# Relative attention: the row maxima turned ahead of the first scores, the delayed product first in its tile, the last product behind the weighing

## The chip, the cores and the metric

The kernel runs on one core of one Trainium2 chip. The metric is the device time of one execution in microseconds (us); a kernel's time is the median of several runs. The engines are TensorE (PE: matmuls; PEld is its weight load), VectorE (DVE), ScalarE (ACT), GpSimd (POOL) and SyncE (SP, which issues most DMAs). Each works its own queue in order and waits on semaphores for the others.

## The reference

The program has two layers. Each modulates a normalised input, runs an attention or mixer, and then a feed-forward part. The change touches only the attention of the second layer, for 2 sequences of 1024 tokens with 16 heads of 8 channels:

```
content = q k^T / sqrt(8)                       # per head, 1024 x 1024
offsets = clip(j - i, -128, 128) + 128          # 257 values
rp      = q Wr^T + br                           # per head, 1024 x 257
pos     = rp gathered along offsets             # relative position term
attn    = softmax(content + pos)
out     = attn v
```

The rest (a mixer of two state-space layers, a routed attention, a layer of eight experts) is the same in both kernels.

## The kernel before, in words

`relative_attention` works through the 2 x 16 = 32 heads one after the other ("head" below: one sequence and one of its heads, `g` in the code). The 1024 rows of a head are 8 tiles of 128 (`t` or `k`, 0 to 7). Work on one head is spread over five passes of the loop, so that in pass `g` different heads are in different steps:

- **Relative products** of head g+4 (`relative`, line 1482): q of tile k times the table, 128 x 257, into PSUM bank 7. ScalarE copies each to SBUF (`copy_rel`, line 1609), and since all share bank 7, product k+1 waits until the copy of product k has ended. When four copies are there, SyncE stores them to HBM (`store_rel`, 1352) and loads them back skewed as a band around the diagonal (`load_band`, 1363). GpSimd trims the band (1443 to 1448).
- **First scores** of head g+2 (`first_scores`, 1504): q times k for one tile of queries, 128 x 1024, into a pair of banks. VectorE takes the row maxima, with the band (`maxima`, 1665 to 1671). When a head's 8 tiles are done it splits the maxima into three bf16 parts (`split_max`).
- **Turning of the maxima** of head g+1 (`turn_max`, 1513): one transpose on TensorE into bank 7. ScalarE copies the turned row (`copy_max`, 1615) and SyncE loads it into the stacked q (`load_max`, 1367), so that the second scores come out with the maximum already subtracted. `TURN_AT = 2` names the tile in which this is done.
- **Second scores** of head g (`second_scores`, 1528), transposed, 128 x 1024 into a pair of banks, and the band added by two or three transposes (1533). ScalarE takes the exponential of a tile (1631).
- **Weighing** (`weigh`, 1544): after every odd tile the exponentials of two tiles times v, with a column of ones for the sum, into bank 6. At the end of a head ScalarE copies bank 6 (1646), TensorE turns it (`turn_out`, 1551) and VectorE divides (`normalise`).

First and second scores take turns in three pairs of banks (`order`, `pair_of`): a use waits until the use three before it has been read, by VectorE for first scores, by the exponential for second scores. So first scores t wait for exponential t, and second scores t+1 for the maxima of tile t-2.

The order of each engine's queue is written out by hand in the functions `body` of the engines. In a pass TensorE issues, tile by tile, second scores t+1, first scores t, relative product t, and after odd tiles the weighing. In tile 2 the turning stands in place of relative product 2, which comes in tile 3, behind second scores 4 and ahead of first scores 3. ScalarE's order is exponential t+1, then the copy of product t; in tile 2 the copy of the maxima, in tile 3 the copies of products 2 and 3. `live(n)` says whether head g+n exists; relative products are issued in passes 0 to 27. Product k of head g+4 waits for the copy of product k-1 (`rel_copied`), and product 2 also for the copy of the maxima (`n_copied`), because that has been in bank 7.

Of the kernel before, what the change touches and what calls it, by code (L numbers as in the profile page):

```python
# [705 lines left out]
NT_B = SEQ // P  # L706
# [408 lines left out]
NG = NB * H1  # L1115
# [135 lines left out]
def relative_attention(nc, core, T, A, dram, v, wstack, oacc):  # L1251
# [9 lines left out]
    with ExitStack() as st:  # L1261
# [6 lines left out]
        TURN_AT = 2  # L1268
# [36 lines left out]
        def rel_bank(g, k):  # L1305

            return 2 + k % 4 if g < 2 else 7
# [13 lines left out]
        def pair_of(kind, g, t):  # L1321

            return 2 * (turn_of[kind, g, t] % 3)

        def stages(body):

            for g in range(NG):
                body(g, g % 4, lambda k: g + k < NG)
# [139 lines left out]
        def _(pe):  # L1468
            ident = T["ident"]

            def relative(g, k):

                if k == 0:
                    pe.wait_ge(q_loaded[g % 3], 16 * NP3 * (g // 3 + 1))
                if k == TURN_AT and g >= 4:
                    pe.wait_ge(n_copied, g - 2)
                n = NT_B * g + k
                if g >= 2:
                    pe.wait_ge(rel_copied, n + 1)
                elif n >= 4:  # L1480
                    pe.wait_ge(rel_copied, n - 2)
                pe.matmul(ps[:, rel_bank(g, k), 0:NREL], stack[Q_][0:KPOS, g % NQ, k * P:(k + 1) * P], wstack[0:KPOS, :], start=True, stop=True)\  # L1482
                  .then_inc(rel_ready, 1)
# [7 lines left out]
            def first_scores(g, t):  # L1491

                if t == 0:
                    pe.wait_ge(keys_loaded[g % NSL], 16 * 2 * NP3 * (g // NSL + 1))
                pair_free(FIRST, g, t)
                bank = pair_of(FIRST, g, t)
                edge = (t + 1) * P
                for c in range(2):
                    lo, hi = c * CH, (c + 1) * CH
                    cut = min(max(edge, lo), hi)  # L1500
                    first = True
                    for a, x0, x1 in ((KL_, lo, cut), (KR_, cut, hi)):
                        if x1 > x0:
                            mm = pe.matmul(ps[:, bank + c, x0 - lo:x1 - lo], stack[Q_][0:KPOS, g % NQ, t * P:(t + 1) * P],  # L1504
                                           stack[a][0:KPOS, g % NSL, x0:x1], start=first, stop=False, skip_group_check=True)
                            first = False
                mm.then_inc(s1_ready, 1)

            def turn_max(g, relatives):

                pe.wait_ge(dstep, 6 * g + 6)
                pe.wait_ge(rel_copied, relatives + 1)
                pe.transpose(ps[0:NP3 * NT_B, 7, 0:P // 2].bitcast(BF16), nparts[:, :], T["ident_bf"][:, :])\
                  .then_inc(n_turned, 1)

            def second_scores(g, t, s4):

                if t == 0:
                    pe.wait_ge(n_loaded, 16 * g + 16)
                pair_free(SECOND, g, t)  # L1520
                bank = pair_of(SECOND, g, t)
                for c in range(2):
                    lo, hi = c * CH, (c + 1) * CH
                    cut = min(max(t * P, lo), hi)
                    first = True
                    for a, x0, x1 in ((KR_, lo, cut), (KL_, cut, hi)):
                        if x1 > x0:
                            pe.matmul(ps[:, bank + c, x0 - lo:x1 - lo], stack[a][0:KALL, s4, t * P:(t + 1) * P],  # L1528
                                      stack[Q_][0:KALL, g % NQ, x0:x1], start=first, stop=False, skip_group_check=True)
                            first = False  # L1530
                for i in range(max(t - 1, 0), min(t + 2, NT_B)):
                    blk = t - i + 1
                    mm = pe.matmul(ps[:, bank + i // 4, (i % 4) * P:(i % 4 + 1) * P], band[:, s4, i, blk * P:(blk + 1) * P],  # L1533
                                   ident[:, :], start=False, stop=False, is_transpose=True, skip_group_check=True)
                mm.then_inc(s2_ready, 1)

            def weigh(g, t, s2):

                if t == 0:
                    pe.wait_ge(v_placed, g + 1)  # L1540
                    pe.wait_ge(normed, g + 1)
                for c in range(2):
                    own = VW * (2 * (t % 2) + c)
                    mm = pe.matmul(ps[own:own + VW, 6, :], vhead[:, s2, t, :], probT[:, t % NPB, c * CH:(c + 1) * CH],  # L1544
                                   start=(t < 2), stop=(t >= NT_B - 2))
                mm.then_inc(weighed, 1)

            def turn_out(g):
                pe.wait_ge(out_copied, g + 1)
                for j in range(CH // P):  # L1550
                    mm = pe.matmul(ps[:, 6, j * P:j * P + 2 * VW], outT[:, j * P:(j + 1) * P], fold[:, :], start=True, stop=True)
                mm.then_inc(o_turned, 1)
# [21 lines left out]
            def body(g, q, live):  # L1574

                def next_relative(k):
                    if live(4):
                        relative(g + 4, k)

                for t in range(NT_B):  # L1580
                    if t < NT_B - 1:
                        second_scores(g, t + 1, q)
                    if t == TURN_AT + 1:
                        next_relative(TURN_AT)
                    if live(2):
                        first_scores(g + 2, t)
                    if t != TURN_AT:
                        next_relative(t)
                    elif live(1):
                        turn_max(g + 1, NT_B * (g + 4) + TURN_AT if live(4) else NT_B * NG)  # L1590
                    if t % 2:
                        pe.wait_ge(expd, NT_B * g + t + 1)
                        weigh(g, t - 1, q % 2)
                        weigh(g, t, q % 2)
                if live(1):
                    second_scores(g + 1, 0, (q + 1) % NSL)
                turn_out(g)

            stages(body)

        @block.scalar
        def _(act):
            act.sem_inc(rel_copied, 1)

            def copy_rel(g, k, s2):
                act.wait_ge(rel_ready, NT_B * g + k + 1)
                if k % HALF == 0:
                    act.wait_ge(band_ready, 2 * g + 1 + k // HALF)
                act.activation(rel[:, s2, k, :], ps[:, rel_bank(g, k), 0:NREL], ACT.Copy).then_inc(rel_copied, 1)  # L1609

            def copy_max(g):
                act.wait_ge(n_turned, g + 1)
                if g:
                    act.wait_ge(n_loaded, 16 * g)
                act.activation(nrow[:, :], ps[0:NP3 * NT_B, 7, 0:P // 2].bitcast(BF16), ACT.Copy).then_inc(n_copied, 1)

            for g in range(2):
                for k in range(NT_B):
                    copy_rel(g, k, g)
            for k in range(NT_B):  # L1620
                copy_rel(2, k, 0)
            copy_max(0)
            for k in range(NT_B):
                copy_rel(3, k, 1)

            def exponentials(g, t):
                act.wait_ge(s2_ready, NT_B * g + t + 1)
                if NT_B * g + t >= NPB:
                    act.wait_ge(weighed, NT_B * g + t + 1 - NPB)
                bank = pair_of(SECOND, g, t)  # L1630
                act.activation(probT[:, t % NPB, :].rearrange("p (c t) -> p c t", t=CH), ps[:, bank:bank + 2, :], ACT.Exp)\  # L1631
                   .then_inc(expd, 1)

            exponentials(0, 0)

            def body(g, q, live):
                for t in range(NT_B):
                    if t < NT_B - 1:
                        exponentials(g, t + 1)
                    if live(1) and t == TURN_AT:  # L1640
                        copy_max(g + 1)
                    if live(4) and t != TURN_AT:
                        for k in ((TURN_AT, t) if t == TURN_AT + 1 else (t,)):
                            copy_rel(g + 4, k, q % 2)
                act.wait_ge(weighed, NT_B * g + NT_B)
                act.activation(outT[:, :], ps[:, 6, :], ACT.Copy).then_inc(out_copied, 1)
                if live(1):
                    exponentials(g + 1, 0)

            stages(body)  # L1650

        @block.vector
# [494 lines left out]
```

## Time and profile before

| | |
|---|---|
| time, median of 3 runs | 1773.35 us (1771.22 to 1776.15) |
| profiled execution | 1773.23 us, its span 1771.5 us |
| busy, share of the span | PE 1435.0 us (81%), DVE 1149.8 (65%), ACT 935.5 (53%), POOL 609.5 (34%) |
| granted TensorE clock, mean | 0.91 of full speed |
| DMA | 190.77 MB, mean 108 GB/s |

The span runs from the first to the last instruction. An engine is busy while one of its instructions runs; waiting, branches and issuing DMAs don't count. In a timeline, a row gives the start and the length of an instruction in us, its engine and line, the operation, what it writes and reads, and in brackets how long the engine had been idle before and what ended that. A start is counted from the start of the span. An ending of a matmul is modelled; starts are more reliable. In a row of windows, the stretch is followed by its length, then busy time and number of instructions of PE, PEld, DVE, ACT and POOL, the granted clock as a share of full speed, the DMA engines' busy share and GB/s. The relative attention's passes lie between about 995 and 1554 us.

### The profile page before, as it was taken

Reading aid. Unit: us, or ns where it says so; the run is one execution under the profiler, and the core shown is the slowest. Engines: PE = TensorE matmul, PEld = TensorE weight load, DVE = VectorE, ACT = ScalarE, POOL = GpSimd, SP = SyncE. Lnnn points to the kernel's source line nnn. Section 1 sums busy time; section 2 is a strip of 40 time slices with the busy share of each in tenths; the row PEclk is TensorE's granted clock in tenths of the full one; section 3 lists DMA queues with packets and bytes.
Section 4 is the critical chain, followed back from the end, with each engine's and each line's share of the span. In section 5 each row is a group of like instructions: output and inputs, shape, how many; then the busy total and the mean of one; then the engine's idle time right before and its main releaser. Section 6 shows DMA issues by size and latency. Waiting matters only on the chain. (4 is left out here: it accounts for less than half of the span.)

```text
span 1771.5 us, 23769 instructions
## 1 busy us (share of the span) xinstructions
PE 1435.0 (81%) x7915; PEld 784.0 (44%) x7916; DVE 1149.8 (65%) x1917; ACT 935.5 (53%) x1664; POOL 609.5 (34%) x518
## 2 busy tenths in 40 slices
PE   7829889738888669999883799999999999964993
PEld 6314444414444435555551344444444444451442
DVE  2699998679999545555453766677677777340221
ACT  2557776367777334544443466666666666521120
POOL 1268885049887020000022333332333333003003
PEclk8859999868999889999975699999999999976997
DMA  1035552025554010000015655555555555032011
GB/s 55 4 123 187 189 189 74 15 75 178 188 182 141 1 28 1 1 1 1 1 41 187 211 172 180 173 179 172 178 175 175 177 171 160 2 122 89 21 31 55
DMA packets 121582, 190.77 MB, mean 108 GB/s; under 512 B 15869, under 2 KB 92643, under 8 KB 121342
## 3 DMA queue, kind: packets, MB, share of 16 engines
q1 hardware_dynamic: 119821, 185.68, 32.9%
q0 software_dynamic: 1648, 3.68, 0.8%
q8 instruction: 61, 1.00, 0.3%
q14 instruction: 52, 0.42, 0.1%
HBM read 145.06 MB, written 43.81 MB: 107 GB/s over the span
## 5 line engine op out<-in xcount | busy, mean ns | idle before, releaser
L1631 ACT ACTIVATE l_probT<-ps 128x1024 f32<-128x1024 f32 x256 | 261.7, 1024 | 158.6 <-PE ps L1533 154.8
L396 POOL TENSOR_TENSOR m_flat<-m_du,m_brow 128x1024 f32<-128x1024 f32 x128 | 306.8, 2407 | 58.4 <-DVE m_hs L673 43.6
L673 DVE TENSOR_TENSOR_SCAN m_hs<-ps,m_flat 128x1024 f32<-128x1024 f32 x128 | 291.0, 2275 | 0.0
L1665 DVE TENSOR_REDUCE l_seen<-ps 128x1 f32<-128x128 f32 (+2 forms) x192 | 119.5, 623 | 128.0 <-PE ps L1504 127.8
L1443 POOL TENSOR_TENSOR l_band<-l_band,l_rel 128x512 f32<-128x512 f32 x64 | 67.1, 1049 | 372.8 <-DMA l_band<-rel_rows 372.8
L568 ACT ACTIVATE ps<-m_delta,m_rate 128x1024 f32<-128x1024 f32 x128 | 143.3, 1120 | 78.8 <-DVE m_hs L673 78.4
L460 PE MATMUL ps<-ident,m_hs 128*128 128x128 f32 x512 | 85.4, 291 | 93.5 <-DVE m_hs L673 90.9
L578 ACT ACTIVATE m_turned<-ps,m_c_cols 128x128 f32<-128x128 f32 x512 | 144.5, 363 | 13.5 <-PE ps L460 13.1
L1667 DVE TENSOR_REDUCE l_seen<-ps 128x1 f32<-128x768 f32 (+2 forms) x192 | 118.5, 617 | 43.3 <-POOL l_band L1448 27.2
L472 PE MATMUL ps<-m_work,ident 128*128 128x512 f32 x256 | 145.2, 650 | 0.0
L1544 PE MATMUL ps<-l_probT,l_vhead 128*32 128x512 f32 x1024 | 137.2, 608 | 4.5 <-ACT l_probT L1631 4.5
L1671 DVE CUSTOM_DVE_ANT_0 l_junk<-ps,l_band 128x384 f32<-128x384 f32 (+1 forms) x256 | 131.6, 514 | 0.0
L1609 ACT ACTIVATE l_rel<-ps 128x257 f32<-128x257 f32 x256 | 96.1, 383 | 54.5 <-PE ps L1482 40.6
L1504 PE MATMUL ps<-l_kl,l_qs 75*128 75x512 bf16 (+3 forms) x384 | 108.8, 339 | 16.4 <-DMA l_kr<-qk_parts 16.0
L1533 PE MATMUL ps<-ident,l_band 128*128 128x128 f32 x704 | 120.2, 274 | 0.0
L1096 DVE TENSOR_REDUCE a_nmax<-ps 128x1 f32<-128x1024 f32 x64 | 75.4, 1219 | 68.2 <-PE ps L969 68.2
L1482 PE MATMUL ps<-wstack,l_qs 75*128 75x257 bf16 x256 | 72.8, 293 | 54.4 <-ACT l_rel L1609 40.3
L460 PEld LDWEIGHTS ps<-ident,m_hs 128*128 128x128 f32 x512 | 56.5, 144 | 121.9 <-issue 63.4
L1528 PE MATMUL ps<-l_qs,l_kl 78*128 78x512 bf16 (+3 forms) x384 | 105.5, 329 | 1.7 <-DMA l_qs<-l_nrow 1.7
L1533 PEld LDWEIGHTS ps<-ident,l_band 128*128 128x128 f32 x704 | 90.8, 142 | 25.8 <-issue 1.0
L999 ACT ACTIVATE a_probT<-ps 128x512 f32<-128x512 f32 x64 | 38.2, 597 | 120.6 <-PE ps L901 120.6
L475 PEld LDWEIGHTS ps<-ident,m_turned 128*128 128x128 f32 x512 | 64.9, 143 | 68.7 <-issue 67.6
(269 smaller groups left out, 2593.6 us busy)
## 6 DMA issues: line engine op xcount, KB each, us to landing
m_brow<-b_rows SPq DMA_DIRECT2D x128, 512.0 KB, 4.4
l_band<-rel_rows SPq DMA_DIRECT2D x64, 768.0 KB, 5.9
rel_rows<-l_rel SPq DMA_DIRECT2D x64, 514.0 KB, 4.2
qk_parts<-p_part SPq DMA_DIRECT2D x9, 512.0 KB, 2.7
l_qs<-qk_parts SPq DMA_DIRECT2D x96, 48.0 KB
l_kl<-qk_parts SPq DMA_DIRECT2D x96, 48.0 KB
l_kr<-qk_parts SPq DMA_DIRECT2D x96, 48.0 KB
e_w<-in_w SPq DMA_DIRECT2D x8, 512.0 KB, 8.6
```

The source lines that it names most:

```text
L396: pool.tensor_tensor(drive[:, g % RING, :], du[:, m, b * SEQ:(b + 1) * SEQ], brow[:, g % RING, :], ALU.mult)\
L460: mm = pe.transpose(ps[:, HT, k * P:(k + 1) * P], hs[:, g % 3, CH + k * P:CH + (k + 1) * P], T["ident"][:, :])
L472: pe.matmul(ps[:, 0, :], T["ident"][:, :], prod[:, g % RING, :], start=False, stop=False, skip_group_check=True)
L568: act.activation(ps[:, pair:pair + 2, :], delta[:, m, b * SEQ:(b + 1) * SEQ].rearrange("p (a t) -> p a t", a=2), ACT.Exp, scale=rate[:, m, ...
L578: ins = act.activation(turned[:, g % 2, k * P:(k + 1) * P], ps[:, HT, k * P:(k + 1) * P], ACT.Copy, scale=c_cols[:, b, k, n:n + 1])
L673: dve.tensor_tensor_scan(hs[:, g % 3, :], ps[:, pair:pair + 2, :].rearrange("p a t -> p (a t)"), drive[:, g % RING, :], 0.0, ALU.mult, ALU ...
L1533: mm = pe.matmul(ps[:, bank + i // 4, (i % 4) * P:(i % 4 + 1) * P], band[:, s4, i, blk * P:(blk + 1) * P], ident[:, :], start=False, stop= ...
L1544: mm = pe.matmul(ps[own:own + VW, 6, :], vhead[:, s2, t, :], probT[:, t % NPB, c * CH:(c + 1) * CH], start=(t < 2), stop=(t >= NT_B - 2))
L1631: act.activation(probT[:, t % NPB, :].rearrange("p (c t) -> p c t", t=CH), ps[:, bank:bank + 2, :], ACT.Exp)\
L1665: dve.tensor_reduce(seen[:, 1, t:t + 1], s1[:, 0:lo], AX.X, ALU.max)
L1667: dve.tensor_reduce(seen[:, 2, t:t + 1], s1[:, hi:SEQ], AX.X, ALU.max)
L1671: dve.tensor_tensor_reduce(junk[:, 0:hi - lo], s1[:, lo:hi], band[:, s4, t, off:off + hi - lo], 1.0, LOWEST, ALU.add, ALU.max, seen[:, 0, ...
```

## The change

Three instructions of each pass change their places, in TensorE's queue and in ScalarE's; no instruction is added or removed.

- The turning of the maxima goes from behind first scores 2 to ahead of them, and its copy on ScalarE from behind exponential 3 to ahead of it.
- Relative product 2, delayed into tile 3, goes from behind second scores 4 to ahead of them, and its copy from behind exponential 4 to ahead of it.
- Relative product 7 goes from ahead of the weighing of tiles 6 and 7 to behind it, and its copy from ahead of the copy of the output to behind it.

```diff
                 for t in range(NT_B):
+                    if t == TURN_AT + 1:
+                        next_relative(TURN_AT)
                     if t < NT_B - 1:
                         second_scores(g, t + 1, q)
-                    if t == TURN_AT + 1:
-                        next_relative(TURN_AT)
+                    if t == TURN_AT and live(1):
+                        turn_max(g + 1, NT_B * (g + 4) + TURN_AT if live(4) else NT_B * NG)
                     if live(2):
                         first_scores(g + 2, t)
-                    if t != TURN_AT:
+                    if t not in (TURN_AT, NT_B - 1):
                         next_relative(t)
-                    elif live(1):
-                        turn_max(g + 1, NT_B * (g + 4) + TURN_AT if live(4) else NT_B * NG)
                     if t % 2:
                         pe.wait_ge(expd, NT_B * g + t + 1)
                         weigh(g, t - 1, q % 2)
                         weigh(g, t, q % 2)
+                next_relative(NT_B - 1)
                 if live(1):
                     second_scores(g + 1, 0, (q + 1) % NSL)
                 turn_out(g)
...
                 for t in range(NT_B):
+                    if live(1) and t == TURN_AT:
+                        copy_max(g + 1)
+                    if live(4) and t == TURN_AT + 1:
+                        copy_rel(g + 4, TURN_AT, q % 2)
                     if t < NT_B - 1:
                         exponentials(g, t + 1)
-                    if live(1) and t == TURN_AT:
-                        copy_max(g + 1)
-                    if live(4) and t != TURN_AT:
-                        for k in ((TURN_AT, t) if t == TURN_AT + 1 else (t,)):
-                            copy_rel(g + 4, k, q % 2)
+                    if live(4) and t not in (TURN_AT, NT_B - 1):
+                        copy_rel(g + 4, t, q % 2)
                 act.wait_ge(weighed, NT_B * g + NT_B)
                 act.activation(outT[:, :], ps[:, 6, :], ACT.Copy).then_inc(out_copied, 1)
+                if live(4):
+                    copy_rel(g + 4, NT_B - 1, q % 2)
                 if live(1):
                     exponentials(g + 1, 0)
```

## Rows read from the trace of the kernel before

**Rows 1.** Windows: output copy of head 0 to that of head 27.
```profile
1016.71:1492.91 476.20, 442.04 (x3106) 228.96 (x3105) 335.67 (x1000) 306.82 (x487) 160.25 (x189) 1.00 0.57 176
```
**Rows 2.** Waits of TensorE, 1000 to 1500 us: total us, times, longest us.
```profile
PE ps L1482 <- ACT l_rel L1609: 35.3, 56, 0.8
```
**Rows 3.** Timeline of one head, TensorE, from the transposes of second scores 3.
```profile
1163.47 0.49 PE L1533 MATMUL ps<-ident,l_band 128*128 128x128 f32 x3
...
1164.34 0.23 PE L1513 MATMUL ps<-ident_bf,l_nparts 128*24 128x128 bf16 x1
...
1164.49 0.39 PE L1528 MATMUL ps<-l_qs,l_kr 78*128 78x512 bf16 x1
...
1164.94 0.49 PE L1533 MATMUL ps<-ident,l_band 128*128 128x128 f32 x3
...
1165.27 0.27 PE L1482 MATMUL ps<-wstack,l_qs 75*128 75x257 bf16 x1
...
1165.38 0.38 PE L1504 MATMUL ps<-l_kl,l_qs 75*128 75x512 bf16 x1
...
1166.82 0.28 PE L1482 MATMUL ps<-wstack,l_qs 75*128 75x257 bf16 x1 [0.85 <-ACT l_rel L1609]
...
1168.03 0.45 PE L1528 MATMUL ps<-l_qs,l_kr 78*128 78x512 bf16 x2
```
**Rows 4.** The same stretch of the timeline: ScalarE, and VectorE's last of tile 2.
```profile
1164.01 1.02 ACT L1631 ACTIVATE l_probT<-ps 128x1024 f32<-128x1024 f32 x1 [1.11 <-PE ps L1533]
...
1164.93 0.25 ACT L1615 ACTIVATE l_nrow<-ps 24x128 bf16<-24x128 bf16 x1
...
1165.72 0.08 DVE L1671 DVE_READ_ACCUMULATOR2_ANT l_seen<- 128x1 f32 x1
...
1166.39 0.38 ACT L1609 ACTIVATE l_rel<-ps 128x257 f32<-128x257 f32 x1
```
**Rows 5.** Timeline of the end of that head, TensorE and ScalarE.
```profile
1172.62 1.02 ACT L1631 ACTIVATE l_probT<-ps 128x1024 f32<-128x1024 f32 x1 [1.00 <-PE ps L1533]
...
1173.98 0.28 PE L1482 MATMUL ps<-wstack,l_qs 75*128 75x257 bf16 x1 [0.41 <-ACT l_rel L1609]
...
1174.19 1.07 PE L1544 MATMUL ps<-l_probT,l_vhead 128*32 128x512 f32 x8
...
1175.63 0.38 PE L1533 MATMUL ps<-ident,l_band 128*128 128x128 f32 x2
...
1176.00 0.97 PEld L1551 LDWEIGHTS ps<-l_fold,l_outT 128*128 128x128 f32 x8 [0.22 <-ACT l_outT L1646]
...
1177.91 1.02 ACT L1631 ACTIVATE l_probT<-ps 128x1024 f32<-128x1024 f32 x1 [0.83 <-PE ps L1533]
```
**Rows 6.** Timeline of head 28 (no relative products): exponential 7 and the weighing.
```profile
1506.44 1.02 ACT L1631 ACTIVATE l_probT<-ps 128x1024 f32<-128x1024 f32 x1 [1.26 <-PE ps L1533]
...
1507.51 1.07 PE L1544 MATMUL ps<-l_probT,l_vhead 128*32 128x512 f32 x8 [0.25 <-ACT l_probT L1631]
```
**Rows 7.** Timeline of head 30 (no first scores, no relative products): turning and copy.
```profile
1529.37 0.49 PE L1533 MATMUL ps<-ident,l_band 128*128 128x128 f32 x3
...
1529.80 0.23 PE L1513 MATMUL ps<-ident_bf,l_nparts 128*24 128x128 bf16 x1
...
1530.82 0.25 ACT L1615 ACTIVATE l_nrow<-ps 24x128 bf16<-24x128 bf16 x1
...
1530.98 1.00 ACT L1631 ACTIVATE l_probT<-ps 128x1024 f32<-128x1024 f32 x1
```
**Rows 8.** SyncE's queue in a steady head and at the start; TensorE's wait there.
```profile
1157.08 0.36 SPq L1352 DMA_DIRECT2D rel_rows<-l_rel  x1
...
1162.31 2.14 SPq L1336 DMA_DIRECT2D l_qs<-qk_parts  x3
...
988.14 0.77 SPq L1367 DMA_DIRECT2D l_qs<-l_nrow  x1
...
995.87 1.03 PE L1528 MATMUL ps<-l_qs,l_kl 78*128 78x512 bf16 x2 [1.67 <-DMA l_qs<-l_nrow]
```

## The prediction, made before the changed kernel ran

> **What bounds the kernel now.** Only the 32 heads of the relative attention are touched, so the rest of the span moves as a block. I read first the busy times of that stretch, then the table of waits for TensorE, then the order of instructions of one head, and last the heads that issue no relative products.
>
> In the stretch from the transposed output of head 0 to that of head 27, 476.20 us for 27 heads or 17.64 us each, TensorE is busy 442.04 us (93%), VectorE 335.67 (70%), ScalarE 306.82 (64%), the DMA engines 57%, and TensorE's granted clock is 1.00, its 2.4 GHz level [rows 1]. So TensorE's own queue sets the length of a head, and the question is where it stands still. The table of waits has one line for it: a relative product waits for ScalarE's copy of the one before, 56 times, 35.3 us [rows 2]. Relative products share PSUM bank 7 and alternate with their copies. Two per head follow too closely: product 3, with 0.85 us idle [rows 3], and product 7, with 0.41 [rows 5]; (0.85 + 0.41) x 28 heads = 35.3. "Idle" begins at a matmul's modelled end, and a TensorE that streamed on would start the next one earlier. The two products of 512 columns of second scores 4 take 0.45 (1164.49 to 1164.94). First scores 3 have as many columns, start at 1165.38, and product 3 follows at 1166.82: of these 1.44 us, 0.99 are standing still. That, not 0.85, is the first wait.
>
> **The change, first part: turning and product 2.** Nothing is added or removed: the same products, copies and DMAs run in another order. I follow one head in the trace's absolute times.
> - In tile 2 the turning moves from behind first scores 2 to behind the band transposes of second scores 3, which start at 1163.47 [rows 3]. Head 30, which has no first scores to issue, already runs in that order: band transposes 1529.37, turning 1529.80, 0.43 apart [rows 7]. So the turning starts at 1163.90 instead of 1164.34, and first scores 2 0.15 behind it (the spacing 1164.34 to 1164.49), at 1164.05.
> - ScalarE takes the copy of the maxima (0.25) before exponential 3. The turning lasts 0.23 and ScalarE starts about 0.05 behind its releaser (transposes 1163.47 + 0.49 = 1163.96, exponential 1164.01) [rows 3, 4]: copy at 1164.18 to 1164.43. What follows it on ScalarE comes 0.16 later (1530.82 to 1530.98, [rows 7]): exponential 3 at 1164.34 instead of 1164.01, to 1165.36. The cost behind this copy between two exponentials is not shown in this very place; the bounds are 0.16 and the copy's whole 0.25, and I take 0.16, because it is that same copy ahead of an exponential; 0.25 would put first scores 3 0.09 later, 2.5 us in all.
> - Product 2 comes when first scores 2 have streamed, 1164.05 + 0.45 = 1164.50. It also needs the copy of the maxima: 1164.43 + 0.05 = 1164.48. Covered, by 0.02.
> - Second scores 4 follow 0.11 behind it (1165.27 to 1165.38), at 1164.61, their transposes 0.45 later at 1165.06, first scores 3 0.33 later at 1165.39 (1164.94 to 1165.27). First scores 3 need the banks that exponential 3 reads: 1165.36 + 0.05 = 1165.41. So 1165.41, practically where it was; the earlier product 2 fills what would be lost.
> - Product 3 is ready at 1165.41 + 0.45 = 1165.86. It waits for the copy of product 2, which ScalarE takes 0.92 behind exponential 3 (1164.01 to 1164.93): 1165.26, 0.38 long [rows 4], so 1165.69 with the 0.05. The wait is gone, with 0.17 to spare.
> - Product 3 to second scores 5 takes 1.21 (1166.82 to 1168.03): 1167.07 instead of 1168.03. **0.96 us per head.** Is anything late then? Second scores 5 need the maximum of tile 2, read out at 1165.80 on VectorE [rows 4]; first scores 2 now start 0.33 behind the transposes of 1163.47, at 1163.80, and then 0.25 later, so the maximum at 1166.05, 1.0 before it is needed.
>
> A rule of the Trainium skill speaks against this part: Perfetto Trace Analysis, section Optimizing Tensor Performance, asks that independent groups of matmuls rotate through PSUM banks so that emptying one overlaps the next. Turning, product 2 and product 3 all use bank 7, and the wait of rows 3 is what the rule describes. By it the wait would only move to product 2; by the rows above first scores 2 cover it by 0.02.
>
> **Second part: product 7 behind the weighing.** Up to first scores 7 the head keeps its spacing, 0.96 earlier. Now the weighing of tiles 6 and 7 stands there, and it needs exponential 7 alone: 1172.62 - 0.96 = 1171.66, 1.02 long [rows 5], 1172.68 + 0.05 = 1172.73. The 0.05 is that of head 28, where the exponential ends at 1507.46 and the weighing starts at 1507.51 [rows 6]. Before it started at 1174.19: 1.46 earlier, of which **0.50 us** come from this part. Behind the weighing comes product 7, 0.11 on TensorE. Its cover: the two transposes of the next second scores 0 start at 1175.63 and take about 0.22, and turning the output waits until 1176.00 for ScalarE's copy [rows 5], 0.15 of standing still. Uncovered it would cost 0.11. The copy of product 7 moves on ScalarE between that output copy and exponential 0 and can delay the latter by up to 0.38; before exponential 1 ScalarE stands idle 0.83 [rows 5], so that is taken up.
>
> **Sum.** 0.96 + 0.50 = 1.46 us for each of 28 heads (0 to 27): 40.9. Heads 28 to 30 have no relative products, and there the turning still delays exponential 3 by 0.33: between 0 and 1.0 together. I take 0.7, because in head 30 the weighing follows that exponential directly, and in 28 and 29 first scores hide part. 40.2 off the profiled execution's 1773.23 (span 1771.5) gives **1733.0 us**; the median of the runs is 1773.35, so the same forecast holds for them.
>
> Bounds: if product 2, first scores 3 and product 7 each lose 0.1 of covers that are 0.02, 0 and 0.04 wide, 28 x 0.3 = 8.4 come back: 1741. If also the standing still before turning the output went, and all of the 0.99, a head would gain 1.7: 1726.
>
> **The rivals.**
> - *The wait moves to product 2.* If first scores 2 hide nothing of turning and copy, 0.23 + 0.05 + 0.25 + 0.05 = 0.58 return per head: gain 0.88 x 28 - 0.7 = 23.9, 1749. For it: a cover of 0.02. Against: 0.60 lie between turning and product 2. Chance 0.06. (This is where the Trainium skill's rule above would end.)
> - *Only the first part pays*: the weighing finds something else late at the old time, so 0.96 x 28 - 0.7 = 26.2, 1747. Against: head 28 runs this order with nothing else late. Chance 0.05.
> - *The order does nothing*, because another wait ends as late in each head: 1773. Against: no second line in the table of waits. Chance 0.03.
> - *Slower: the row of maxima arrives late.* Product 7's copy starts SyncE's chain: store, six key loads, a band load, query loads, and only then the load of the maxima, which the next head's second scores 0 need. From the store (1157.08) to the end of the query loads (1162.31 + 2.14) are 7.37 us [rows 8]. Product 7's copy now ends 0.38 behind the output copy, that is by 1176.00 - 1.46 - 0.05 + 0.38 = 1174.87, 0.2 later than the store that follows it shows (1157.08 + 17.64 = 1174.72), so the load starts by 1182.3. It is needed behind the next head's weighing and product 7, 1174.19 + 17.64 - 2 x 1.46 + 1.07 + 0.11 = 1190.1. That leaves 7.8 us. The only time the trace shows TensorE waiting for it, 988.14 to 995.87 is 7.7, behind two band loads at once. It decides from 7.8; beyond 7.8 + 1.46 = 9.3 the kernel is slower, at 9.8 by 0.5 x 28 = 14: 1787. Against: in a steady head one band load is ahead, not two. Chance 0.04.
>
> **How the numbers follow.** My forecast has 0.82. About 0.3%, 5.3 us, can be told from no change. Faster: 0.82 + 0.06 + 0.05, less a little for a mixture, 0.92; same 0.04; slower 0.04. The range 1727 to 1744 holds the forecast with its bounds, and leaves out the rivals.
>
> **What would show it.** Right: the line of waits for relative products is gone; output copies 16.2 us apart; product 3 directly behind first scores 3; the weighing of tiles 6 and 7 released by the exponential, with a few tenths idle; exponential 3 0.3 later within its head. Wrong: TensorE waiting for the copy of the maxima at product 2, for exponential 3 at first scores 3 by more than 0.1, or for the load of the maxima's row.

## The result, and the profile after

The kernel got faster, by a little more than half of what was forecast: 1749.74 us (1746.60 to 1754.23, four runs) against 1772.28 for the kernel before, a ratio of 0.9872 [0.984, 0.9905]. The forecast was 1733.0, the range 1727 to 1744; the time lies 5.7 above its end. The profiled execution took 1746.8 us with a span of 1745.1.

First the same stretch as in [rows 1], output copy of head 0 to that of head 27 (columns as there), and the one line of waits of TensorE's matmuls from 1000 to 1460 us (total us, times, longest us), which answers to [rows 2]:

```profile
1017.30:1468.30 451.00, 437.51 (x3107) 228.97 (x3106) 326.93 (x1000) 299.77 (x486) 157.81 (x187) 0.99 0.60 185
```
```profile
PE ps L1528 <- DMA l_qs<-l_nrow: 9.7, 14, 1.7
```

The line of waits for relative products is gone; in its place TensorE waits for the row of maxima, the place that the rival on the slower side had named. The stretch shrank by 25.20 us (0.93 per head, to a mean of 16.70) where 27 x 1.46 = 39.4 were forecast. The start of head 0 is 0.6 later and the rest of the kernel 1.8 shorter: -25.2 + 0.6 - 1.8 = -26.4, the difference of the spans (1771.5 - 1745.1).

The distances of the output copies say more than their mean. Twelve of the 27 heads (the first six among them) take 16.13 to 16.15, which is the forecast (17.64 - 1.46 = 16.18). Fourteen take 16.3 to 17.3, and one 22.76. Over 27 x 16.135 these are 15.4 us too many, 6.6 of them in that one head. So the order does within a head what was forecast, and most heads are then held up by something else.

One head in which little is held up (16.51 long), TensorE, its weight loads (PEld) and ScalarE, beside [rows 3 to 5]. The copy in the first row is that of the product 7 ahead of it:

```profile
1148.26 0.38 ACT L1610 ACTIVATE l_rel<-ps 128x257 f32<-128x257 f32 x1
...
1153.89 0.49 PE L1533 MATMUL ps<-ident,l_band 128*128 128x128 f32 x3
...
1154.32 0.23 PE L1513 MATMUL ps<-ident_bf,l_nparts 128*24 128x128 bf16 x1
...
1154.58 0.27 ACT L1616 ACTIVATE l_nrow<-ps 24x128 bf16<-24x128 bf16 x1 [1.27 <-PE ps L1513]
...
1154.75 1.00 ACT L1632 ACTIVATE l_probT<-ps 128x1024 f32<-128x1024 f32 x1
...
1154.92 0.27 PE L1482 MATMUL ps<-wstack,l_qs 75*128 75x257 bf16 x1
...
1155.81 0.39 PE L1504 MATMUL ps<-l_kl,l_qs 75*128 75x512 bf16 x1
...
1156.25 0.27 PE L1482 MATMUL ps<-wstack,l_qs 75*128 75x257 bf16 x1
...
1157.45 0.45 PE L1528 MATMUL ps<-l_qs,l_kr 78*128 78x512 bf16 x2
...
1162.04 1.02 ACT L1632 ACTIVATE l_probT<-ps 128x1024 f32<-128x1024 f32 x1 [1.00 <-PE ps L1533]
...
1163.12 0.16 PEld L1544 LDWEIGHTS ps<-l_probT,l_vhead 128*32 128x32 f32 x8 [0.63 <-ACT l_probT L1632]
...
1164.11 0.28 PE L1482 MATMUL ps<-wstack,l_qs 75*128 75x257 bf16 x1
...
1164.50 0.11 PEld L1528 LDWEIGHTS ps<-l_qs,l_kl 78*128 78x128 bf16 x2 [0.30 <-DMA l_qs<-l_nrow]
```

Step by step against the forecast: turning 0.43 behind the transposes (0.43), exponential 3 behind the copy by 0.17 (0.16), product 3 at 2.36 behind the transposes (2.39; before 3.35), without a wait; the weighing 1.08 behind exponential 7 (1.07); product 7 behind it, at 1164.11. Only the last line was not forecast: 0.30 for the row.

Now SyncE's queue, first two band loads of the kernel before that belong beside [rows 8], then that stretch after the change (the length is that of the issue):

```profile
1154.54 0.37 SPq L1363 DMA_DIRECT2D l_band<-rel_rows  x1
...
1161.89 0.37 SPq L1363 DMA_DIRECT2D l_band<-rel_rows  x1
```

```profile
1149.76 0.37 SPq L1363 DMA_DIRECT2D l_band<-rel_rows  x1
1150.22 0.46 SPq L1352 DMA_DIRECT2D rel_rows<-l_rel  x1
1150.73 2.25 SPq L1343 DMA_DIRECT2D l_kl<-qk_parts  x3
1153.02 2.10 SPq L1343 DMA_DIRECT2D l_kr<-qk_parts  x3
1157.25 0.36 SPq L1363 DMA_DIRECT2D l_band<-rel_rows  x1
1157.66 2.14 SPq L1336 DMA_DIRECT2D l_qs<-qk_parts  x3
1159.85 0.73 SPq L1367 DMA_DIRECT2D l_qs<-l_nrow  x1
1160.68 0.37 SPq L1352 DMA_DIRECT2D rel_rows<-l_rel  x1
1165.99 0.37 SPq L1363 DMA_DIRECT2D l_band<-rel_rows  x1
```

From the store at 1150.22 to the load of the maxima at 1159.85 are 9.63 us, where [rows 8] gave 7.37 to the end of the query loads. The store stands 0.46 behind a band load, and the next band load, which may go only when that store has landed, comes 7.0 later; issuing the store and the key loads fills 4.9 of that, and then SyncE waits. Before, the store came 2.5 behind the band load (1154.54 to 1157.08), and the next band load 4.8 later, directly behind the key loads. From band load to band load of the same half this pass of SyncE takes 16.23 (1149.76 to 1165.99), more than the 16.13 of a head that nothing holds up. The waits of SyncE's queue, first before (1000 to 1500 us), then after (1000 to 1460):

```profile
SPq L1363 <- DMA rel_rows<-l_rel: 113.9, 31, 5.2
SPq L1352 <- ACT l_rel L1609: 106.1, 56, 3.2
SPq L1367 <- ACT l_nrow L1615: 17.2, 23, 2.8
```
```profile
SPq L1363 <- DMA rel_rows<-l_rel: 185.7, 50, 6.5
SPq L1352 <- ACT l_rel L1610: 14.4, 15, 3.8
SPq L1343 <- PE ps L1533: 2.5, 5, 0.8
SPq L1367 <- ACT l_nrow L1616: 0.4, 1, 0.4
```

If waiting for an engine is called SyncE's slack, and waiting for a landing is not, then, divided by the heads in the stretch (500 / 17.64 = 28.3 and 460 / 16.70 = 27.5), SyncE had 4.35 us of slack per head before and has 0.63 now, though a head became only 0.93 shorter; the waits for landings grew from 4.0 to 6.75. The median from issue to landing (columns: transfer, issues, size, us):

```profile
rel_rows<-l_rel SPq DMA_DIRECT2D x64, 514.0 KB, 4.2
```
```profile
rel_rows<-l_rel SPq DMA_DIRECT2D x64, 514.0 KB, 6.4
```

The first is before, the second after. That is the reading that the experiments were to test: a store issued right behind a band load of 768 KB in the same queue lands later, so that the chain band load, store, landing, band load is now as long as a head or longer.

The same two traces, parted by half and counted from the band load ahead, say more (medians of the heads from 1020 to 1440 us). The second half's store is issued 3.0 behind its band load before and 0.46 after, yet it lands 6.94 and 7.43 behind it, in both kernels some 2 us after that band load has landed (2.1 and 1.9). For the first half's store, with query loads and row in between, it is 9.70 and 9.21. So an earlier store brings no earlier landing, and the 4.35 above was mostly not slack: the two stretches from band load to landing add up to 16.64 in either kernel. They left 1.0 of a head of 17.64; the gain was 0.93. The heads of 16.13 live on a lead of SyncE: it issues the load of maxima 7.2 ahead of the output copy of head 0, but only 3.2 to 5.1 ahead at heads 6 to 19. During the head of 22.76 the lead grew back to 9.4, and the five heads behind it take 16.13 again.

Last the head of 22.76: the wait and, in steps of 5 us, what followed it (columns as in the first fence; the granted clock is the third figure from the end).

```profile
1333.10 0.60 PE L1528 MATMUL ps<-l_qs,l_kl 78*128 78x512 bf16 x2 [1.71 <-DMA l_qs<-l_nrow]
```
```profile
1330.00:1335.00 5.00, 3.19 (x20) 1.97 (x20) 4.33 (x12) 2.23 (x5) 2.87 (x3) 0.88 0.39 133
1335.00:1340.00 5.00, 5.00 (x22) 3.49 (x22) 1.79 (x6) 1.78 (x3) 0.00 (x0) 0.50 0.77 252
1340.00:1345.00 5.00, 5.00 (x24) 1.64 (x21) 1.43 (x4) 1.71 (x4) 3.05 (x4) 0.60 0.56 178
1345.00:1350.00 5.00, 5.00 (x40) 2.70 (x42) 3.88 (x13) 3.86 (x7) 2.74 (x3) 1.00 0.53 185
```

The row came 1.71 late, TensorE stood still, and by the 0.88 and the 0.60 of these rows its granted clock lay at 0.50, its 1.2 GHz level, from some 1333.8 to 1344.0. The missing shares of the clock, (0.12 + 0.50 + 0.40) x 5 = 5.1, and the wait make 6.8, about the 6.6 that this head is too long.

### The profile page after: what moved, and what is told of

It is laid out like the page before. It is cut to its first block and busy times, and to the rows that moved or that the text cites. A ratio compares the mean times of both kernels' runs of the same rounds, so it can differ in the third digit from the quotient of the medians.

```text
span 1745.1 us, 23769 instructions
## 1 busy us (share of the span) xinstructions
PE 1427.8 (82%) x7915; PEld 783.3 (45%) x7916; DVE 1141.4 (65%) x1917; ACT 928.2 (53%) x1664; POOL 608.8 (35%) x518
```

## The experiments

These names occur in the expectations. Theory A: only the place of the load of maxima in SyncE's order makes the row late. Theory A2: SyncE's in-order queue as a whole has become as long as a head. Theory B: the same bytes in a shorter head make every transfer late, whatever the order. Theory C: TensorE's clock falls by itself in the denser queue. For the later runs, theory D: the smaller rest comes from VectorE and GpSimd standing in each other's way; and its rival E: it comes from transfers. All waits below are read from 1000 to 1460 us.

Changes of SyncE's order are shown against its loop in the changed kernel, in short form (the `if` lines as comments, the counts of stores and a wait for second scores left out):

```
store_rel(g + 3, 1); load_keys(g + 3); load_band(g + 3, 1)   # if live(3)
load_q(g + 5)                                                # if live(5)
load_max(g + 1)                                              # if live(1)
store_rel(g + 4, 0); load_band(g + 4, 0)                     # if live(4)
```

**The two parts by themselves.** The first keeps turning and product 2 in the new order and puts product 7 back, with its copy on ScalarE (TensorE's part is shown):

```
-                    if t not in (TURN_AT, NT_B - 1):
+                    if t != TURN_AT:
                         next_relative(t)
...
-                next_relative(NT_B - 1)
```

> The first part of the change alone: turning ahead of first scores 2 and product 2 first in tile 3, product 7 as before, SyncE's order as before. By the terms of the prediction a head takes 17.63 - 0.96 = 16.67, and 26 us are gained: 1747. Theory A: SyncE's sum of 16.3 to 17.3 is close to that, so some heads are late and the time is 1747 to 1753. If the first part were worth less than forecast in heads without a wait for the row, they would be longer than 16.75.

Measured 1747.42 (1741.93 to 1748.35), ratio 0.9866 [0.9846, 0.9887]. In the trace, which is of the fastest execution, 25 of the 27 heads take 16.63. The term of the first part is 17.64 - 16.63 = 1.01 (forecast 0.96), and product 7 still has its wait:

```profile
PE ps L1482 <- ACT l_rel L1609: 11.2, 27, 0.4
```

The other kernel leaves turning and product 2 as before and moves product 7 alone, with its copy; here against the kernel before, TensorE's part:

```
-                    if t != TURN_AT:
+                    if t not in (TURN_AT, NT_B - 1):
                         next_relative(t)
...
+                next_relative(NT_B - 1)
                 if live(1):
                     second_scores(g + 1, 0, (q + 1) % NSL)
```

> The second part of the change alone: product 7 and its copy behind the weighing and the output copy, the rest as before. By the prediction's term 0.50 us per head: heads of 17.13, 28 x 0.5 = 14 us, 1758 (1756 to 1761). Theory A2: 17.13 is above SyncE's 16.4 to 17, so the term shows in full, but a few heads may be late. Theory B says the same. If the term were wrong in itself (0 to 0.2), 1766 to 1772.

Measured 1757.30 (1756.29 to 1760.02), ratio 0.9907 [0.9886, 0.9929]; every head takes 17.13 to 17.14: 0.50, as forecast. So both terms are right by themselves, and together they make 16.13 wherever nothing holds a head up. Yet the whole change is no faster than its first part: the last 0.50 was lost. SyncE shows why. In these two kernels, per head and worked out as above, its waits for engines are 1.9 at heads of 17.13 (50.5 us for ScalarE) and 0.5 at 16.63 (9.7 for ScalarE, 4.1 for TensorE), and the waits for landings are 5.7 and 6.7. The two stretches from band load to landing add up to 16.65 and 16.58: both kernels' heads are long enough for them, the second just so, and the next 0.5 has nothing to take it from.

**Is it only the place of the row?** Two orders bring the load of maxima forward, first ahead of band load and queries, then the queries with it:

```
 load_keys(g + 3)
+load_max(g + 1)
 load_band(g + 3, 1)
 load_q(g + 5)
-load_max(g + 1)
```

> The changed kernel, with one edit in SyncE's queue: the load of the maxima's row goes from behind the second band load and the query loads to ahead of both. Theory A (SyncE's order): the row is late because SyncE works in order through two store-to-band round trips per head, 7.0 and 5.6 us, with keys, queries and row behind them, 16.3 to 17.3 us together against 16.14 for TensorE. Then here TensorE waits for the row nowhere, all 28 heads take 16.14 us, the time is 1733 (1729 to 1738). Theory B (transfers): the same bytes in a shorter head make every transfer late, whatever the order; then the time stays at 1745 to 1752 and TensorE waits for this row or another load. Theory C: TensorE's clock falls by itself in the denser queue; then 1745 to 1752 with stretches of granted clock 0.5 without a wait ahead of them.

Measured 1747.22 (1745.69 to 1751.83), ratio 0.9869 [0.9845, 0.9892]. Theory A's 1733 is missed. The wait moved to the query loads, which now stand last behind the band load; the only wait for the row in this stretch is that ahead of head 0, which the kernel before has too (995.87 in [rows 8]):

```profile
PE ps L1483 <- DMA l_qs<-qk_parts: 7.0, 9, 1.3
```

```
 load_keys(g + 3)
+load_q(g + 5)
+load_max(g + 1)
 load_band(g + 3, 1)
-load_q(g + 5)
-load_max(g + 1)
```

> The changed kernel with the query loads and the load of the maxima's row both ahead of the second band load, so that SyncE issues them while the store of the relative products travels. Theory A: SyncE's sum per head falls by about 2 us below 16.14, no head is late: 1733 (1729 to 1737), and the store lands in about 4.2 us again (6.4 in the changed kernel), because it is no longer issued right behind a band load. Theory B: 1745 to 1752. Theory C: 1745 to 1752 with a clock of 0.5 in places.

Measured 1744.71 (1741.04 to 1750.80), ratio 0.9856 [0.9834, 0.9878], heads 16.61 in the mean. Its waits, TensorE and then SyncE:

```profile
PE ps L1529 <- DMA l_qs<-l_nrow: 10.8, 19, 0.9
```
```profile
SPq L1363 <- DMA rel_rows<-l_rel: 190.7, 28, 8.3
```

The row is now at most 0.9 late and no head longer than 17.27, but TensorE still waits in many of them, and SyncE spends 190.7 us on landings. Theory A falls: with the row brought forward either the queries are late, or the row still is. The landing of a store did not shorten either (7.1 in the median, 4.2 expected): both stores of a head now stand directly behind a band load, 0.45 to 0.47.

The same order in the kernel before:

> The kernel before, with the SyncE order of the run above (queries and row ahead of the second band load). All theories: 1773, within 4 us of the kernel before, heads of 17.63 us, because there TensorE waits only for the copies of relative products 2 and 6. If it were faster by more than 6 us, the gain of the run above would belong to SyncE's order and not to the change.

Measured 1771.66 (1769.19 to 1773.92), ratio 1.0002 [0.9989, 1.0015]: with 17.63 per head the queue's order is worth nothing, as expected.

**Is it SyncE's issuing?** The load of maxima is issued twice, first into a spare tile; apart from that tile and the doubled counts of the two waits for this load, the rest is the changed kernel:

```
-sp.dma_start(stack[Q_][MAX_ROWS, g % NQ, :], nrow[:, :]).then_inc(n_loaded, 16)
+for to in (spare[:, :], stack[Q_][MAX_ROWS, g % NQ, :]):
+    sp.dma_start(to, nrow[:, :]).then_inc(n_loaded, 16)
```

> The changed kernel, with the load of the maxima's row issued twice per head (first into a spare tile, then in its place, 6 KB each): 0.75 us more of SyncE's issue time per head, no bytes to speak of. Theory A2: SyncE's length goes from 16.4 to 17 up to 17.1 to 17.7, all heads but the first few are late, 28 x (17.4 - 16.6) more than the changed kernel: 1765 (1757 to 1772). Theory B (bytes): 1747 to 1752, no change against the changed kernel.

Measured 1746.04 (1737.93 to 1747.69), ratio 0.9835 [0.9804, 0.9865]: not slower, where theory A2 forecast 1765. The queue's waits say where the 0.73 of the extra issue went:

```profile
SPq L1364 <- DMA rel_rows<-l_rel: 162.9, 47, 6.3
SPq L1353 <- ACT l_rel L1612: 12.8, 14, 3.2
```

The waits for landings are 22.8 us less in 460, about 0.8 per head: issuing went into time in which SyncE would have waited for a landing. The store behind the second issue goes out 0.76 later behind its band load (4.19 instead of 3.43) and takes 0.62 less to land (5.15 instead of 5.77). In the form "the issues add up to a head" theory A2 falls; the chain is made of transfers. In two heads of this trace, 21.62 and 22.71 long, the clock fell as above, behind waits for the row of 2.00 and 1.65.

**Taking the wait for the landing off the chain.** Each band load is issued one step later, behind the *next* store, so that its own store has half a head to land; one semaphore for each half replaces the common count of stores:

```
 store_rel(g + 3, 1)
+load_band(g + 3, 0)
 load_keys(g + 3)
-load_band(g + 3, 1)
 load_q(g + 5)
 load_max(g + 1)
 store_rel(g + 4, 0)
-load_band(g + 4, 0)
+load_band(g + 3, 1)
```

> The changed kernel, with SyncE's order turned into a pipeline: each band load is issued behind the NEXT store of relative products, not behind its own, so that SyncE never stands waiting for a store to land (same transfers, same bytes; one semaphore per half). After the two runs with the row moved forward, theory A in its first form (only the row's place) has fallen. Theory A2 (serial round trips): SyncE's length per head is store behind band load, wait until it lands (7 us), band load, store, keys and queries by issue (7 to 8 us), wait; 16.4 to 17 us in any order in which a band load follows its own store. Here the waits are gone: all heads 16.14, the time 1733 (1729 to 1738), no wait of SyncE for stored rows over 2 us. Theory B (throughput of the transfers at a shorter head): 1741 to 1752, heads 16.5 and over, TensorE waits for some load.

Measured 1737.88 (1735.33 to 1738.58), ratio 0.9796 [0.9777, 0.9815], at the upper end of what theory A2 forecast; heads 16.13 to 16.76, 16.35 in the mean, not all 16.14. In these heads the row is never waited for, and SyncE waits for ScalarE again; TensorE's and SyncE's waits:

```profile
PE ps L1545 <- DVE oacc L1702: 2.4, 8, 0.4
```
```profile
SPq L1353 <- ACT l_rel L1611: 183.0, 35, 6.9
SPq L1364 <- DMA rel_rows<-l_rel: 3.0, 1, 3.0
```

183.0 / 28.1 heads are 6.5 us of waiting for ScalarE, with landings off the chain. The same order in the kernel before:

> The kernel before with the same pipelined order of stores and band loads. Both theories: no change, 1772 within 5, heads of 17.63, as SyncE had time to spare there (its stores waited for ScalarE's copies). Faster by more than 6 us would mean that this order is worth something without the change.

Measured 1771.16 (1767.93 to 1773.83), ratio 0.9995 [0.9982, 1.0008], heads 17.63. So the order gives some 12 us to the changed kernel and nothing to the one before: what it removes is a limit that the change ran into. Theories B and C fall with it: the same bytes pass in heads of 16.35 without a late row, and in this and the next two kernels the granted clock does not fall in any of the 27 heads.

**The rest.** In the kernel with both band loads later, VectorE's splitting of the maxima often meets GpSimd's work on the band, which the late band load starts. One head, and a later one with the end of the split, the division behind it and TensorE's first weighing:

```profile
1166.09 1.22 DVE L1689 CAST l_nparts<-l_nmax 128x8 bf16<-128x8 f32 x1
1167.34 0.17 DVE L1692 TENSOR_TENSOR l_nmax<-l_nmax,l_nparts 128x8 f32<-128x8 f32 x1
...
1298.02 1.20 DVE L1692 TENSOR_TENSOR l_nmax<-l_nmax,l_nparts 128x8 f32<-128x8 f32 x1
...
1299.57 0.29 DVE L1702 TENSOR_TENSOR oacc<-ps,l_inv 128x32 f32<-128x32 f32 x2
```
```profile
1166.00 1.28 POOL L1449 TENSOR_TENSOR l_band<-l_band,l_inside 128x512 f32<-128x512 f32 x1
...
1297.93 1.27 POOL L1449 TENSOR_TENSOR l_band<-l_band,l_inside 128x512 f32<-128x512 f32 x1
```
```profile
1300.01 1.07 PE L1545 MATMUL ps<-l_probT,l_vhead 128*32 128x512 f32 x8 [0.43 <-DVE oacc L1702]
```

VectorE's two long operations on 8 columns end at 1167.31 and 1299.22, GpSimd's at 1167.28 and 1299.20. In the second head the division comes so late that the weighing waits for it: that is the line of 8 waits above, and those 8 heads are exactly the ones over 16.5. Two kernels move that band load; first to behind the keys, with `load_band(g + 3, 1)` directly after `load_keys(g + 3)`:

> The pipelined order of stores and band loads, but the second half's band load is issued behind the key loads (about 3.5 us earlier in the head than in the first pipelined run, where it came last). Theory D: what was left there (heads of 16.13 to 16.76) comes from GpSimd's trimming of that half running just while VectorE splits the maxima; VectorE's 8-column copies and subtractions took up to 1.2 us instead of 0.17 and ended as GpSimd's instructions ended. Here the trimming is over before the split: copies of 0.17 to 0.2 us, all heads 16.13 to 16.2, the time 1733 (1730 to 1737), 3 to 6 us less than the first pipelined run. Rival E (transfers): the two band loads close together and the short wait for the second store bring the lateness back: heads of 16.3 to 16.7, 1738 to 1746, with TensorE or SyncE waiting for a transfer.

Measured 1735.98 (1735.46 to 1737.06), ratio 0.9799 [0.9786, 0.9813]; heads mostly 16.13 to 16.14, mean 16.23. No weighing waits for the division here; four heads of 16.34 to 17.22 wait for the row, 2.0 together. The expected 3 to 6 us less than the kernel before it were 1.9, within the spread of both. Then between the load of maxima and the store, with `load_band(g + 3, 1)` directly ahead of `store_rel(g + 4, 0)`:

> The same, with the second half's band load between the load of the maxima's row and the first half's store: the trimming should end 0 to 1 us into the split. Theory D: the copies are slow again in part of the heads (0.3 to 0.8 us in the mean), heads between 16.13 and 16.6, the time between the run above and the first pipelined run, 1734 to 1739. Rival E: as the run above, since the bytes and the order of the waits are nearly those.

Measured **1732.23** (1730.82 to 1734.28), ratio 0.9778 [0.9761, 0.9795]: the best version, faster than the kernels before and after the change and than the 1734 to 1739 expected, and the time once forecast. VectorE's copy of 8 columns in the stretch from 1020 to 1460 us, in the three kernels in the order told (columns: count, busy us, mean ns, idle ahead):

```profile
L1689 DVE CAST l_nparts<-l_nmax 128x8 bf16<-128x8 f32 x80 | 45.4, 568 | 2.7
```
```profile
L1688 DVE CAST l_nparts<-l_nmax 128x8 bf16<-128x8 f32 x83 | 15.8, 191 | 2.8
```
```profile
L1689 DVE CAST l_nparts<-l_nmax 128x8 bf16<-128x8 f32 x81 | 40.1, 495 | 2.8
```

The collision is there, goes away behind the keys, and is back in the last. The weighing's wait for the division goes and comes with it: in the last kernel it is back 7 times, in the 7 heads over 16.5. So theory D holds for the heads: 27 of them take 441.49 and 439.97 with the collision, 438.12 without. That the last kernel is the fastest all the same lies outside them: it begins head 0 earlier (output copy at 1014.68 against 1018.66), and its end is 1.6 us shorter. That begin lies anywhere from 1013.38 to 1018.80 in the traces of this document, so it need not come from the order. The ratios' intervals overlap; whether the last order is really the better one is open.

## Why the prediction was wrong

- *The order within a head*: right. Every step of both parts came within 0.05 of its forecast, the first part alone gave 1.01 (forecast 0.96), the second 0.50 (0.50), both together 16.13 to 16.15 per head where no transfer was late.
- *Covers of 0.02, 0 and 0.04*: they held; no wait at product 2, none at first scores 3. The prediction read the bank rule of the Trainium skill (Perfetto Trace Analysis, Optimizing Tensor Performance) so that the wait would move to product 2; the trace doesn't agree, product 2 starts 1.03 behind the transposes, as forecast.
- *Heads 28 to 30*: forecast 0.7 lost (0 to 1.0); the four distances of their output copies add up to 59.49 against 59.05, 0.44 lost.
- *The step that failed* is that of the SyncE rival: "From the store (1157.08) to the end of the query loads (1162.31 + 2.14) are 7.37 us [rows 8]", and "in a steady head one band load is ahead, not two". The 7.37 was taken as fixed. It contains the way from the store to the next band load, which must wait for the store's landing: 4.8 in that row, 7.0 in the changed kernel, where the store stands 0.46 behind the band load instead of 2.5. The rival followed one such stretch and not SyncE's whole pass; the two add up to 16.64, against a forecast head of 16.18. The store also starts late: product 7's copy ends at 1148.64 (1148.26 + 0.38), but SyncE stands waiting for the landing before until 1149.76, and the store is issued at 1150.22. Put into the rival's own sum, 7.8 - (9.63 - 7.37) - (1150.22 - 1148.69) = 4.0 us were left for the load of maxima; it took 4.65 (1159.85 to 1164.50).
- *The rival's price* was wrong too: 14 us on the slower side. Late heads cost tenths (14 waits, 9.7 us), one lost the clock, and the kernel kept 22.5 us of the gain. The time, 1749.74, came out beside the prices of "the wait moves to product 2" (1749) and "only the first part pays" (1747), but neither's place is in the trace: the nearness is chance, and product 7 behind the weighing pays its 0.50 alone.
- *The sum of the miss*: in the profiled execution 1746.8 - 1733.0 = 13.8. The 27 heads are 451.00 - 27 x 16.18 = 14.1 too long, start and end take back 0.3. The two longer runs, 1752.67 and 1754.23, left no trace; their mean granted clock, 0.903 against 0.906, is lower by what one more fall like that of the long head would take (10.2 us at half the clock, an estimate). With landings off the chain the forecast is reached (1732.23), though 16.30 per head shows that not all late heads are gone.
- *The lower bound*, a gain of 1.7 per head, adds up to 1.64 from its own terms (1.46 + 0.15 + 0.03), about 1728; it had no part in the miss.

What is shown: SyncE's chain from band load to store to band load held the changed kernel back (the order that takes landings off it gives 12 us, and nothing in the kernel before). That a store lands late when a band load is right ahead of it is shown within one execution, that of the fastest kernel: of a head's two stores of equal size the one 0.47 behind a band load lands in 7.88 (6.8 to 8.9), the one 7.5 behind in 4.30 (3.6 to 4.8). That it comes from standing in one queue is argued: where a store stands directly behind a band load that is still on its way, it lands 1.6 to 2.1 after that load (medians of the traces), whether it was issued 0.45 or 3.0 behind it. The Trainium skill (DMA: Bandwidth & Descriptors, Two DMAs through the same engine are not ordered) says that within one queue of one DMA engine descriptors start in order but are pipelined; these landings fit that, but no run shows the starts. It was not tried with the stores in another queue. Of the rest over 16.135, the heads over 16.5 wait for VectorE's division in two of the last three kernels and for the row in the one between. Open is why a late row costs the clock in some heads only.

## What to carry to other kernels

Before shortening a loop, follow each in-order issuing queue through one whole pass, from landing to landing: issue of a load, issue and landing of the store behind it, the next load that waits for that landing, until the pass is round. What a pass has left over that sum bounded the gain here: it was 17.64 - 16.64 = 1.0, and 1.46 were forecast. Its waits for engines are no measure of it: 4.35 before, and they fell by some 4 us while a head fell by 1.0, since a store issued earlier behind a large load did not land earlier. Where a load must wait for the store just ahead of it in a queue, put another step's transfers between them; that cost nothing while the loop was long, and was worth 12 to 17.5 us here once it was short.

## What the runs showed of the hardware

A copy of 8 columns on VectorE that met a GpSimd operation ended with that operation: 1.22 us, where the median of the kernel without the meeting is 0.17. The Trainium skill (SBUF — State Buffer, Who interferes with whom) says that a cast on VectorE can need the port pair that it shares with GpSimd, and that whoever comes second is blocked for the other's whole instruction; the ends 0.03 apart agree. It reached TensorE only where the division behind it came late, 8 of 27 heads. An issue of 0.73 us added to SyncE's full queue cost nothing, since it fell into a wait for a landing. And a store's landing followed the landing of the band load right ahead of it by 1.6 to 2.1 us (medians), whether it was issued 0.46 or 3.0 us behind that load.
